# The first pair of gate samples also by seven block products

## The chip, the cores and the metric

One Trainium2 chip, one core. The metric is the device time of one execution in microseconds, the median of three runs; lower is better.

## The reference

```python
# x: (8, 512, 256); per sample a profile chooses down_w, up_w, ln_g, ln_b
z = relu(x @ Wd + bd);  y = x + z @ Wu + bu
c = layernorm(y) * g + b
c = act_qdq(c)                                  # one scale for the whole tensor: max|c| / 32767
up = act_qdq(c @ lpbq_dequant(w_up).T)          # w_up, w_gate: (768, 256), 4 bits, blocks of 32
gate = act_qdq(c @ lpbq_dequant(w_gate).T)
gate = act_qdq(gate * fixed_qdq_u16(sigmoid(gate)))
o = act_qdq(gate * up)
return x + o @ lpbq_dequant(w_down).T
```

`act_qdq` rounds to integers by a scale taken from the maximum of the whole tensor, so every such step is a point that all samples must reach before any goes on.

## The kernel before

The samples are eight tiles of 512 positions. Each tile passes down and up projection, statistics, normalising and a transposition to `c`, which stays in `ubuf`; the gate weights are rounded by VectorE at the start and transposed by TensorE. When the maximum of `c` is known (`global_max` on VectorE, `spread_max` on TensorE), the first two tiles are rounded by VectorE and multiplied plainly: 6 output blocks x 2 contractions x 2 tiles = 24 products of 128x128 by 512 columns. The other six tiles are rounded by GpSimd and go in pairs by seven block products instead of eight, a step being three products; these need sums of the rounded tiles (`sum_c`) and of the gate weights (`sum_gate_weights`), made by GpSimd. Then come the maximum of the gates, the up projection, and the rest. A product in f32 is two records in the trace, a transposition one.

Of the kernel before, what the change touches and what calls it, by code (L numbers as in the profile page):

```python
# [5 lines left out]
P = 128  # L6
# [4 lines left out]
ALU = mybir.AluOpType  # L11
ACT = mybir.ActivationFunctionType
# [12 lines left out]
def adaln_ffn_kernel(nc, x, x_turned, profile, down_w, down_b, up_w, up_b, ln_g, ln_b, w_gate, w_up, w_down, out):  # L25
# [33 lines left out]
    HS = S // 2  # L59
    GPLAIN = 2  # L60
    GPAIRS = range(1, T // 2)
    GSTEPS = ("P2", "P1", "P6", "P5", "P3", "P7", "P4")
# [21 lines left out]
    with ExitStack() as ctx:  # L84
# [199 lines left out]
        cround, cq_ok, cround2, cq2_ok = (sem(n) for n in ("cround", "cq_ok", "cround2", "cq2_ok"))  # L284
        gsum_ok, gsumw_ok, gprod_ps, gcopy_sb, gadd_ok = (sem(n) for n in ("gsum_ok", "gsumw_ok", "gprod_ps", "gcopy_sb", "gadd_ok"))
        pair_ps = sem("pair_ps")
# [29 lines left out]
        def gsum(p, m):  # L316

            if p < T // 2 - 1:
                return gsum_at[p - 1][:, S * (m - 1):S * m]
            return wnat[0][:, S * (m - 1):S * m] if m < 4 else gint[:, :, :].rearrange("p a n -> p (a n)").bitcast(F32)[:, 0:S]  # L320
# [4 lines left out]

        gsumw = gbuf[:, WN:TI]
        gtemp = wdeq[0]

        def gdone(p, step, unit=GUNITS - 1):

            return GUNITS * (len(GSTEPS) * (p - 1) + GSTEPS.index(step)) + unit + 1

        def gcopied(p, step, unit=GUNITS - 1):
            return NGCOPY * (p - 1) + GUNITS * GCOPIES.index(step) + unit + 1

        GADDS = ("o11", "o11", "o11", "o12", "o22")

        def gadded(p, name, unit=GUNITS - 1):
            return NGADD * (p - 1) + GADDS.index(name) + 1 + (unit if name == "o11" else 0)
        assert IC * HC == 12  # L340
# [93 lines left out]
        def _(pool):  # L434
# [18 lines left out]
            def quantise_weight(m):  # L453
# [10 lines left out]
                pool.tensor_tensor(fine, fine, s, ALU.mult).then_inc(wdeq_ok, 1)  # L464

            add_bias(0)
            add_bias(1)
            for t, n, lo, hi in STAT_PARTS:
                pool.wait_ge(var_ok, n + 1)
                pool.tensor_tensor(rstd[:, t % 2, lo:hi], rstd[:, t % 2, lo:hi], half_neg[:, lo:hi], ALU.pow).then_inc(pow_ok, 1)  # L470
                pool.wait_ge(pow_ok, n + 1)

                pool.tensor_tensor(nmr[:, t % 2, lo:hi], nmean[:, t % 2, lo:hi], rstd[:, t % 2, lo:hi], ALU.mult).then_inc(rstd_ok, 1)  # L473
                if t + 2 < T:
                    add_bias(t + 2)
                if t == T - 1:
                    pool.wait_ge(rstd_ok, n + 1)
                    pool.wait_ge(c_ps, T - 2)
                    for q in range(lo, hi):
                        ins = pool.tensor_scalar(yn[t % 2][:, H * q:H * (q + 1)], ys[t % 2][:, H * q:H * (q + 1)],  # L480
                                                 rstd[:, t % 2, q:q + 1], nmr[:, t % 2, q:q + 1], ALU.mult, ALU.add)
                    ins.then_inc(yn2_ok, 1)

            def round_c(t):

                n = 2 * (t - GPLAIN)
                ct = ubuf[:, TE * t:TE * (t + 1)]
                pool.tensor_scalar(ct, ct, col(INV_C), INT_ROUND, ALU.mult, ALU.add).then_inc(cround2, 1)
                pool.wait_ge(cround2, t - GPLAIN + 1)
                pool.tensor_scalar(ct, ct, -INT_ROUND, 1.0, ALU.add, ALU.mult).then_inc(cq2_ok, 1)  # L490

            def sum_c(p):

                pool.wait_ge(cq2_ok, 2 * p)
                n = 4 * (p - 1)
                pool.tensor_tensor(gsum(p, 1), gx(p, 1, 0), gx(p, 1, 1), ALU.add).then_inc(gsum_ok, 1)
# [5 lines left out]

            def sum_gate_weights():

                w = {(k, c): wgT[:, I * k + I // 2 * c:I * k + I // 2 * (c + 1)] for k in range(2) for c in range(2)}
                ws = [gsumw[:, I // 2 * m:I // 2 * (m + 1)] for m in range(4)]
                pool.wait_ge(pair_sb, 3)
                pool.tensor_tensor(ws[0], w[0, 1], w[0, 0], ALU.subtract).then_inc(gsumw_ok, 1)
                pool.wait_ge(gsumw_ok, 1)
                pool.tensor_tensor(ws[1], w[1, 1], ws[0], ALU.subtract).then_inc(gsumw_ok, 1)  # L510
                pool.tensor_tensor(ws[2], w[1, 1], w[0, 1], ALU.subtract).then_inc(gsumw_ok, 1)
                pool.wait_ge(gsumw_ok, 2)
                pool.tensor_tensor(ws[3], w[1, 0], ws[1], ALU.subtract).then_inc(gsumw_ok, 1)

            pool.wait_ge(cq_ok, HC + 1)
            round_c(2)
            round_c(3)
            sum_c(1)
            sum_gate_weights()
            quantise_weight(1)  # L520
# [73 lines left out]
        def _(act):  # L594
# [65 lines left out]

            def copy_gate(t):

                for q in range(NPAIR):
                    act.wait_ge(pair_ps, NPAIR * t + q + 1)
                    act.wait_ge(max_bc, 1)
                    act.activation(gbuf[:, bass.ds(TI + TI * t + 2 * S * q, 2 * S)], ps[:, 2 * q:2 * q + 2, :],  # L666
                                   ACT.Copy).then_inc(pair_sb, 1)

            act.wait_ge(wT_ps, 1)
            for b in range(NPAIR):  # L670
                act.activation(wgT[:, 4 * P * b:4 * P * (b + 1)], ps[:, b, :], ACT.Copy).then_inc(pair_sb, 1)
            for t in range(GPLAIN):
                copy_gate(t)

            def copy_products(p, step):
# [4 lines left out]
                for unit in range(GUNITS):  # L680
                    act.wait_ge(gprod_ps, gdone(p, step, unit))
                    if step == "P7" and p > 1 and unit == 0:
                        act.wait_ge(gadd_ok, gadded(p - 1, "o22"))
                    act.activation(to[:, S * unit:S * (unit + 1)], ps[:, bank + unit, :], ACT.Copy).then_inc(gcopy_sb, 1)  # L684
# [114 lines left out]
        def _(dve):  # L799
# [129 lines left out]

            for c in range(HC):  # L930
                ct = ubuf[:, S * c:S * (c + 1)]
# [7 lines left out]

            def take_gmax(t):  # L940
                for q in range(NPAIR):
                    dve.wait_ge(pair_sb, 3 + NPAIR * t + q + 1)
                    reduce_abs(mx[:, bass.ds(NPAIR * t + q, 1)],
                               gbuf[:, bass.ds(TI + TI * t + 2 * S * q, 2 * S)]).then_inc(gmax_ok, 1)

            def take_top(n, source):
                dve.reduce_max(top[:, n:n + 1], source, AX.X).then_inc(gtop_ok, 1)

            for t in range(GPLAIN):
                take_gmax(t)  # L950
                take_top(t, gtile(t))
                if t == 0:
                    weight_scales(2)

            def add_gate(p, name):

                o = GPLAIN + (GUNITS + 3) * (p - 1)
                if name == "o11":
# [19 lines left out]
            def take_gate_max(p, name):  # L978
# [3 lines left out]
                else:  # L982
                    dve.wait_ge(gadd_ok, gadded(p, name))
                n = GPLAIN * IC // 2 + 4 * (p - 1) + 2 * i + c
                reduce_abs(mx[:, n:n + 1], gtile(2 * p + i, c)).then_inc(gmax_ok, 1)

            def take_gate_top(p):
                n = GPLAIN + (GUNITS + 3) * (p - 1) + GUNITS + 2
                take_top(n, gtile(2 * p + 1, 0))

            for p in GPAIRS:
                add_gate(p, "o11")
                take_gate_max(p, "o11")
                if p > 1:
                    take_gate_top(p - 1)
                add_gate(p, "o12")
                take_gate_max(p, "o12")
# [229 lines left out]
        def _(pe):  # L1227
# [69 lines left out]
            transpose_y(T - 3)  # L1297

            def turn_weight(m, lo, hi, bank):

# [30 lines left out]
            spread_max()  # L1331
            keep_clock(WARM[3])
            pe.wait_ge(pair_sb, 3)

            def project(wT, position, counted, pairs=range(NPAIR), by_chunks=False, last=False):

                for q in pairs:
                    pe.wait_ge(pair_sb, NPAIR * counted + q + 1)
                    for j in (2 * q, 2 * q + 1):
                        for c in range(HC):  # L1340
                            if by_chunks and j == 0:
                                pe.wait_ge(cq_ok, c + 1)
                            ins = pe.matmul(ps[:, j, :], wT[:, I * c + P * j:I * c + P * (j + 1)],  # L1343
# [3 lines left out]
                    ins.then_inc(pair_ps, 1)  # L1347

            project(wgT, 0, 0, by_chunks=True)
            pe.wait_ge(cq_ok, HC + 1)  # L1350
            project(wgT, 1, 1)

# [10 lines left out]
            def gate_product(p, step):  # L1363
# [5 lines left out]
                if step in ("P5", "P6", "P7", "P3"):  # L1369
                    pe.wait_ge(gsum_ok, 4 * p)  # L1370
                    pe.wait_ge(gsumw_ok, 4)
                else:
                    pe.wait_ge(cq2_ok, 2 * p)
                for unit in range(GUNITS):
                    if step in ("P2", "P1"):
                        if p == 1:
                            pe.wait_ge(pair_sb, 3 + NPAIR * (GPLAIN - 1) + (bank + unit) // 2 + 1)
                        elif step == "P2":
# [129 lines left out]
```

## Time and profile before

| | before |
|---|---|
| median of 3 runs | 338.02 us (337.37 to 338.18) |
| profiled execution | 338.12 us, span 336.3 us |
| TensorE busy | 301.2 us (90%) |
| VectorE busy | 281.1 us (84%) |
| ScalarE busy | 190.6 us (57%) |
| GpSimd busy | 151.5 us (45%) |
| TensorE in the chain that ended last | 68% |
| granted clock of TensorE, 55 to 140 us | 1.00 |

The span is one execution as the profiler saw it. Shares of busy time are averages over stages; the chain that ended last tells which engine a stretch waits for.

### The profile page before, as it was taken

Reading aid. Unit: us, or ns where it says so; the run is one execution under the profiler, and the core shown is the slowest. Engines: PE = TensorE matmul, PEld = TensorE weight load, DVE = VectorE, ACT = ScalarE, POOL = GpSimd, SP = SyncE. Lnnn points to the kernel's source line nnn. Section 1 sums busy time; section 2 is a strip of 40 time slices with the busy share of each in tenths; the row PEclk is TensorE's granted clock in tenths of the full one; section 3 lists DMA queues with packets and bytes.
Section 4 is the critical chain, followed back from the end, with each engine's and each line's share of the span. In section 5 each row is a group of like instructions: output and inputs, shape, how many; then the busy total and the mean of one; then the engine's idle time right before and its main releaser. Section 6 shows DMA issues by size and latency. Waiting matters only on the chain.

```text
span 336.3 us, 2916 instructions
## 1 busy us (share of the span) xinstructions
PE 301.2 (90%) x898; PEld 156.4 (47%) x898; DVE 281.1 (84%) x359; ACT 190.6 (57%) x199; POOL 151.5 (45%) x105
## 2 busy tenths in 40 slices
PE   7979998999999999999999999930079999999996
PEld 7646677444444445344444444410077444444443
DVE  1968998869689584988999989999999997999933
ACT  1049877132646455379999978899984720403100
POOL 0467763599999500033347009999785000000000
PEclk9999999999999999999999999995569999999999
DMA  7999800000000000004407100055753006133212
GB/s 257 340 379 384 300 1 3 0 0 0 0 2 0 0 1 0 0 2 187 187 16 311 47 0 0 1 204 213 265 194 125 0 24 228 43 129 108 82 43 95
DMA packets 14031, 35.06 MB, mean 104 GB/s; under 512 B 1321, under 2 KB 7233, under 8 KB 13249
## 3 DMA queue, kind: packets, MB, share of 16 engines
q1 hardware_dynamic: 13088, 33.58, 26.8%
q10 hardware_dynamic: 928, 1.31, 1.1%
q8 instruction: 6, 0.10, 0.1%
q14 instruction: 9, 0.07, 0.1%
HBM read 24.40 MB, written 10.49 MB: 104 GB/s over the span
## 4 chain that ended last, share of the span: by engine, by line
PE 68%; DVE 19%; issue 5%; ACT 4%; DMA 2%; POOL 1%; SPq 0%; DVEq 0%; ACTq 0%; POOLq 0%
PE ps L1343 28%; PE ps L1398 14%; PE ps L1469 9%; PE ps L1442 6%; PE ps L1242 4%; PE ps L1252 4%; DVE mx L809 3%; DVE gint L1099 2%; DVE wuT L1099 2%; ACT ps L763 2%; DVE gbuf L1170 2%; DMA gbuf<-in_L_cond_ln_b 2%; DVE gbuf L1147 2%; PE ps L1263 1%; DVE wuT L1133 1%
## 5 line engine op out<-in xcount | busy, mean ns | idle before, releaser
L1343 PE MATMUL ps<-ubuf,wuT 128*128 (+1 forms) x192 | 83.0, 593 | 0.0
L1343 PEld LDWEIGHTS ps<-ubuf,wuT 128*128 128x128 f32 x192 | 36.2, 190 | 45.2 <-issue 44.4
L1231 PE MATMUL ps<-ident 128*128 128x128 f32 x132 | 21.0, 325 | 24.8 <-DVE mx L1099 22.6
L809 DVE TENSOR_REDUCE mx<-ubuf 128x1 f32<-128x1024 f32 (+1 forms) x31 | 35.0, 1178 | 0.4 <-ACT ubuf L704 0.3
L809 DVE TENSOR_REDUCE mx<-gbuf 128x1 f32<-128x1536 f32 (+1 forms) x18 | 27.9, 1566 | 5.2 <-ACT gbuf L666 4.9
L1398 PE MATMUL ps<-ubuf,gbuf 128*128 128x512 f32 x72 | 32.0, 594 | 0.3 <-ACT gbuf L666 0.3
L1231 PEld LDWEIGHTS ps<-ident 128*128 128x128 f32 x132 | 19.8, 235 | 26.6 <-DVE mx L1099 23.0
L561 POOL TENSOR_SCALAR gbuf<-gbuf,sc 128x3072 int16<-128x3072 f32 (+1 forms) x9 | 22.9, 2544 | 17.8 <-DVE sc L829 17.0
L684 ACT ACTIVATE gbuf<-ps 128x512 f32<-128x512 f32 x36 | 21.5, 597 | 16.5 <-PE ps L1398 16.4
L704 ACT ACTIVATE ubuf<-ps 128x1024 f32<-128x1024 f32 x24 | 23.2, 1011 | 2.7 <-PE ps L1343 2.7
L1170 DVE SCALAR_TENSOR_TENSOR gbuf<-ps,sc,gbuf 128x512 f32<-128x512 f32 (+1 forms) x23 | 16.4, 723 | 9.5 <-PE ps L1469 9.5
L448 POOL TENSOR_TENSOR gbuf<-gbuf 128x1024 f32<-128x1024 f32 x8 | 18.9, 2365 | 11.3 <-DMA gbuf<-in_L_cond_up_b 11.3
L1398 PEld LDWEIGHTS ps<-ubuf,gbuf 128*128 128x128 f32 x72 | 13.5, 190 | 17.3 <-issue 15.8
L535 POOL TENSOR_SCALAR gint<-gbuf,sc 128x1536 int16<-128x1536 f32 (+1 forms) x3 | 5.9, 1976 | 34.8 <-DVE sc L829 29.1
L1343 PE MATMUL ps<-ubuf,gbuf 128*128 128x512 f32 x48 | 20.8, 594 | 0.7 <-DVE ubuf L933 0.7
L1442 PE MATMUL ps<-ubuf,wdT 128*128 128x512 f32 (+1 forms) x52 | 20.8, 561 | 0.4 <-ACT ubuf L776 0.4
L1398 PE MATMUL ps<-gbuf 128*128 128x512 f32 x48 | 20.9, 592 | 0.0
L1469 PE MATMUL ps<-gbuf 128*128 128x512 f32 (+1 forms) x48 | 19.0, 542 | 0.3 <-DVE gbuf L1170 0.3
L763 ACT ACTIVATE ps<-ubuf,sc 128x1536 int32<-128x1536 f32 x12 | 18.2, 1535 | 1.4 <-DVE mx L1099 1.0
L624 ACT ACTIVATE gbuf<-gbuf,ubuf 128x256 f32<-128x256 f32 x28 | 14.6, 590 | 7.7 <-POOL ubuf L473 7.7
L1252 PE MATMUL ps<-gbuf 128*128 128x256 f32 x64 | 16.1, 395 | 2.7 <-issue 1.6
L574 POOL TENSOR_SCALAR ubuf<-ubuf,sc 128x3072 int16<-128x3072 f32 (+1 forms) x7 | 17.2, 2462 | 2.6 <-ACT ps L763 2.4
(157 smaller groups left out, 580.8 us busy)
## 6 DMA issues: line engine op xcount, KB each, us to landing
up_spill<-ubuf SPq DMA_DIRECT2D x4, 1536.0 KB, 5.0
gbuf<-in_x SPq DMA_DIRECT2D x8, 512.0 KB, 8.2
ubuf<-in_x_turned SPq DMA_DIRECT2D x7, 512.0 KB, 8.8
ubuf<-up_spill SPq DMA_DIRECT2D x2, 1536.0 KB, 9.0
gbuf<-up_spill SPq DMA_DIRECT2D x4, 768.0 KB, 5.1
out<-gbuf SPq DMA_DIRECT2D x11, 256.0 KB, 2.0
gbuf<-in_x_turned SPq DMA_DIRECT2D x4, 512.0 KB, 4.1
gbuf<-in_x_turned SPq DMA_DIRECT2D x8, 256.0 KB, 3.4
```

What stands on the lines that cost most here:

```text
L561: pool.tensor_scalar(h16[:, 2 * TI * t + lo:2 * TI * t + hi], gtile(t)[:, lo:hi], col(K_H), -1.0, ALU.mult, ALU.mult)\
L684: act.activation(to[:, S * unit:S * (unit + 1)], ps[:, bank + unit, :], ACT.Copy).then_inc(gcopy_sb, 1)
L704: act.activation(ubuf[:, o:o + 2 * S], ps[:, 2 * q:2 * q + 2, :], ACT.Copy).then_inc(pair_sb, 1)
L763: act.activation(ua[n % 2].bitcast(I32), half_of(t, half), ACT.Abs, scale=col(K_U)).then_inc(uabs_ok, 1)
L809: return dve.tensor_reduce(o, i, axes, ALU.max, apply_absolute_value=True)
L1170: dve.scalar_tensor_tensor(to[:, lo:hi], ps[:, source, lo:hi], col(S_O), x[:, lo:hi], ALU.mult, ALU.add)\
L1231: pe.matmul(ps[:, bank, 0:P], ident[:, :], ident[:, :], start=k == 0, stop=k == n - 1)
L1252: ins = pe.matmul(ps[:, YB + 2 * (t % 2) + q // 2, H * (q % 2):H * (q % 2 + 1)], zT[t % 2][:, P * q:P * (q + 1)], wu[t], start=True, stop= ...
L1343: ins = pe.matmul(ps[:, j, :], wT[:, I * c + P * j:I * c + P * (j + 1)], ubuf[:, bass.ds(TE * position + S * c, S)], start=c == 0, stop=c ...
L1398: pe.matmul(ps[:, bank + unit, :], w, moving, start=fresh, stop=True, skip_group_check=not fresh).then_inc(gprod_ps, 1)
L1442: ins = pe.matmul(ps[:, 2 * s + c, a:b], wdT[:, H * j + P * c:H * j + P * (c + 1)], oq32[s][:, S * j + a:S * j + b], start=j == a == 0, st ...
L1469: ins = pe.matmul(ps[:, bank, lo:hi], weights[name](i), operand(p, name)[:, S * i + lo:S * i + hi], start=fresh and i == 0, stop=i == IC / ...
```

## The change

The first two tiles become a pair like the others (`GPLAIN = 0`). Their sums are made by GpSimd as soon as VectorE has rounded both tiles, ahead of the rounding of tiles 2 and 3. The four sums of gate weights are no longer made from the transposed weights after the first pair's sums: GpSimd makes them from the untransposed weights, one during the statistics and three behind them, into `wuT`, which is still free; TensorE transposes them behind the spread of the maximum, in place of five warm-up products, and ScalarE copies them. The halves of the first tile are rounded in reverse order, since the first step needs the second half. Waits for sums become finer.

```diff
-    GPLAIN = 2
-    GPAIRS = range(1, T // 2)
+    GPLAIN = 0
+    GPAIRS = range(T // 2)
...
+            def sum_gate_weights(m):
+
+                one, two = {0: (gate_nat(0, 1), gate_nat(0, 0)), 1: (gate_nat(1, 1), gate_sum(0)),
+                            2: (gate_nat(1, 1), gate_nat(0, 1)), 3: (gate_nat(1, 0), gate_sum(1))}[m]
+                if m in (1, 3):
+                    pool.wait_ge(gsumn_ok, m)
+                pool.tensor_tensor(gate_sum(m), one, two, ALU.subtract).then_inc(gsumn_ok, 1)
...
+                if t == T - 3:
+                    pool.wait_ge(wdeq_ok, 1)
+                    sum_gate_weights(0)
...
+            for m in range(1, 4):
+                sum_gate_weights(m)
...
             def sum_c(p):
 
-                pool.wait_ge(cq2_ok, 2 * p)
-                n = 4 * (p - 1)
+                pool.wait_ge(cq2_ok, 2 * p) if p else pool.wait_ge(cq_ok, HC + 1)
+                if p == 2:
+                    pool.wait_ge(gprod_ps, gdone(0, "P7"))
+                n = 4 * p
...
-            pool.wait_ge(cq_ok, HC + 1)
+            sum_c(0)
             round_c(2)
             round_c(3)
             sum_c(1)
-            sum_gate_weights()
             quantise_weight(1)
...
-            for t in range(GPLAIN):
-                copy_gate(t)
+            for b in range(NPAIR):
+                act.wait_ge(gsumT_ps, b + 1)
+                act.activation(gsumw[:, 4 * P * b:4 * P * (b + 1)], ps[:, SUM_BANK + b, :], ACT.Copy).then_inc(gsumw_ok, 1)
...
-            for c in range(HC):
+            for c in reversed(range(HC)):
...
-            for t in range(GPLAIN):
-                take_gmax(t)
-                take_top(t, gtile(t))
-                if t == 0:
-                    weight_scales(2)
...
-                if p > 1:
+                if p > 0:
                     take_gate_top(p - 1)
+                if p == 1:
+                    weight_scales(2)
...
+            def turn_gate_sums():
+
+                for n in range(IC * HC):
+                    if n % 4 == 0:
+                        pe.wait_ge(gsumn_ok, min((n + 3) // GUNITS, HC * 2 - 1) + 1)
+                    ins = pe.transpose(ps[:, SUM_BANK + n // 4, P * (n % 4):P * (n % 4 + 1)], wuT[:, P * n:P * (n + 1)], ident[:, :])
+                    if n % 4 == 3:
+                        ins.then_inc(gsumT_ps, 1)
...
             spread_max()
-            keep_clock(WARM[3])
+            turn_gate_sums()
             pe.wait_ge(pair_sb, 3)
...
-            project(wgT, 0, 0, by_chunks=True)
-            pe.wait_ge(cq_ok, HC + 1)
-            project(wgT, 1, 1)
...
                 if step in ("P5", "P6", "P7", "P3"):
-                    pe.wait_ge(gsum_ok, 4 * p)
-                    pe.wait_ge(gsumw_ok, 4)
+                    pe.wait_ge(gsum_ok, 4 * p + {"P6": 2, "P5": 2, "P3": 3, "P7": 4}[step])
+                    pe.wait_ge(gsumw_ok, NPAIR)
+                elif p:
+                    pe.wait_ge(cq2_ok, 2 * p)
                 else:
-                    pe.wait_ge(cq2_ok, 2 * p)
+                    pe.wait_ge(cq_ok, {"P2": 1, "P1": 2, "P4": HC + 1}[step])
```

## Rows read from the trace of the kernel before

**Rows 1.** Chain that ended last, 57 to 105 us: start us, us, what.

```profile
57.50 0.49 PE ps L1329 x2
...
59.82 20.85 PE ps L1343 x48
...
81.78 22.58 PE ps L1398 x52
104.36 0.87 PE ps L1309 x8
```

**Rows 2.** Timeline of GpSimd, 53 to 73 us: start, duration, line, idle before.

```profile
53.07 1.10 POOL L480 TENSOR_SCALAR gbuf<-gbuf,ubuf 128x256 f32<-128x256 f32 x2
62.02 1.12 POOL L488 TENSOR_SCALAR ubuf<-ubuf,sc 128x1024 f32<-128x1024 f32 x1 [7.86 <-DVE ubuf L936]
...
67.94 1.27 POOL L498 TENSOR_TENSOR gbuf<-gbuf,ubuf 128x512 f32<-128x512 f32 x1
...
71.73 1.01 POOL L508 TENSOR_TENSOR gbuf<-gbuf 128x384 f32<-128x384 f32 x1
```

More of the change, by code:

```diff
@@ L284, in adaln_ffn_kernel @@
         cround, cq_ok, cround2, cq2_ok = (sem(n) for n in ("cround", "cq_ok", "cround2", "cq2_ok"))
-        gsum_ok, gsumw_ok, gprod_ps, gcopy_sb, gadd_ok = (sem(n) for n in ("gsum_ok", "gsumw_ok", "gprod_ps", "gcopy_sb", "gadd_ok"))
+        gsum_ok, gsumn_ok, gsumT_ps, gsumw_ok, gprod_ps, gcopy_sb, gadd_ok = (
+            sem(n) for n in ("gsum_ok", "gsumn_ok", "gsumT_ps", "gsumw_ok", "gprod_ps", "gcopy_sb", "gadd_ok"))
         pair_ps = sem("pair_ps")
@@ L318, in gsum @@
             if p < T // 2 - 1:
-                return gsum_at[p - 1][:, S * (m - 1):S * m]
+                return gsum_at[p % 2][:, S * (m - 1):S * m]
             return wnat[0][:, S * (m - 1):S * m] if m < 4 else gint[:, :, :].rearrange("p a n -> p (a n)").bitcast(F32)[:, 0:S]
@@ L326, in adaln_ffn_kernel, with gate_nat, gate_sum @@
         gsumw = gbuf[:, WN:TI]
+        def gate_nat(k, c):
+            return wdeq[0].rearrange("p (j k n) -> p j k n", j=IC, k=HC)[:, GUNITS * c:GUNITS * (c + 1), k, :]
+        def gate_sum(m):
+            return wuT[:, I // 2 * m:I // 2 * (m + 1)].rearrange("p (j n) -> p j n", n=P)
+        SUM_BANK = GUNITS + 1
         gtemp = wdeq[0]
         def gdone(p, step, unit=GUNITS - 1):
-            return GUNITS * (len(GSTEPS) * (p - 1) + GSTEPS.index(step)) + unit + 1
+            return GUNITS * (len(GSTEPS) * p + GSTEPS.index(step)) + unit + 1
         def gcopied(p, step, unit=GUNITS - 1):
-            return NGCOPY * (p - 1) + GUNITS * GCOPIES.index(step) + unit + 1
+            return NGCOPY * p + GUNITS * GCOPIES.index(step) + unit + 1
         GADDS = ("o11", "o11", "o11", "o12", "o22")
         def gadded(p, name, unit=GUNITS - 1):
-            return NGADD * (p - 1) + GADDS.index(name) + 1 + (unit if name == "o11" else 0)
+            return NGADD * p + GADDS.index(name) + 1 + (unit if name == "o11" else 0)
         assert IC * HC == 12
@@ L482, in _ @@
                     ins.then_inc(yn2_ok, 1)
+            for m in range(1, 4):
+                sum_gate_weights(m)
             def round_c(t):
-                n = 2 * (t - GPLAIN)
                 ct = ubuf[:, TE * t:TE * (t + 1)]
                 pool.tensor_scalar(ct, ct, col(INV_C), INT_ROUND, ALU.mult, ALU.add).then_inc(cround2, 1)
-                pool.wait_ge(cround2, t - GPLAIN + 1)
+                pool.wait_ge(cround2, t - 1)
                 pool.tensor_scalar(ct, ct, -INT_ROUND, 1.0, ALU.add, ALU.mult).then_inc(cq2_ok, 1)
             def sum_c(p):
-                pool.wait_ge(cq2_ok, 2 * p)
-                n = 4 * (p - 1)
+                pool.wait_ge(cq2_ok, 2 * p) if p else pool.wait_ge(cq_ok, HC + 1)
+                if p == 2:
+                    pool.wait_ge(gprod_ps, gdone(0, "P7"))
+                n = 4 * p
                 pool.tensor_tensor(gsum(p, 1), gx(p, 1, 0), gx(p, 1, 1), ALU.add).then_inc(gsum_ok, 1)
@@ L501, in sum_c @@
                 pool.tensor_tensor(gsum(p, 3), gx(p, 0, 0), gx(p, 1, 0), ALU.subtract).then_inc(gsum_ok, 1)
[L503 to L513, printed above, removed]
-            pool.wait_ge(cq_ok, HC + 1)
+            sum_c(0)
             round_c(2)
@@ L659, in copy_weights @@
                                    ACT.Copy).then_inc(wT_sb, 1)
[L661 to L667, printed above, removed]
             act.wait_ge(wT_ps, 1)
@@ L681, in copy_products @@
                     act.wait_ge(gprod_ps, gdone(p, step, unit))
-                    if step == "P7" and p > 1 and unit == 0:
+                    if step == "P7" and p > 0 and unit == 0:
                         act.wait_ge(gadd_ok, gadded(p - 1, "o22"))
@@ L938, in _ @@
             weight_scales(1)
[L940 to L944, printed above, removed]
             def take_top(n, source):
                 dve.reduce_max(top[:, n:n + 1], source, AX.X).then_inc(gtop_ok, 1)
-            for t in range(GPLAIN):
-                take_gmax(t)
-                take_top(t, gtile(t))
-                if t == 0:
-                    weight_scales(2)
             def add_gate(p, name):
-                o = GPLAIN + (GUNITS + 3) * (p - 1)
+                o = (GUNITS + 3) * p
                 if name == "o11":
@@ L983, in take_gate_max @@
                     dve.wait_ge(gadd_ok, gadded(p, name))
-                n = GPLAIN * IC // 2 + 4 * (p - 1) + 2 * i + c
+                n = 4 * p + 2 * i + c
                 reduce_abs(mx[:, n:n + 1], gtile(2 * p + i, c)).then_inc(gmax_ok, 1)
             def take_gate_top(p):
-                n = GPLAIN + (GUNITS + 3) * (p - 1) + GUNITS + 2
+                n = (GUNITS + 3) * p + GUNITS + 2
                 take_top(n, gtile(2 * p + 1, 0))
@@ L1331, in _, with project @@
             spread_max()
-            keep_clock(WARM[3])
+            turn_gate_sums()
             pe.wait_ge(pair_sb, 3)
-            def project(wT, position, counted, pairs=range(NPAIR), by_chunks=False, last=False):
+            def project(wT, position, counted, pairs=range(NPAIR), last=False):
                 for q in pairs:
@@ L1340, in project @@
                         for c in range(HC):
-                            if by_chunks and j == 0:
-                                pe.wait_ge(cq_ok, c + 1)
                             ins = pe.matmul(ps[:, j, :], wT[:, I * c + P * j:I * c + P * (j + 1)],
@@ L1369, in gate_product @@
                 if step in ("P5", "P6", "P7", "P3"):
-                    pe.wait_ge(gsum_ok, 4 * p)
-                    pe.wait_ge(gsumw_ok, 4)
+                    pe.wait_ge(gsum_ok, 4 * p + {"P6": 2, "P5": 2, "P3": 3, "P7": 4}[step])
+                    pe.wait_ge(gsumw_ok, NPAIR)
+                elif p:
+                    pe.wait_ge(cq2_ok, 2 * p)
                 else:
-                    pe.wait_ge(cq2_ok, 2 * p)
+                    pe.wait_ge(cq_ok, {"P2": 1, "P1": 2, "P4": HC + 1}[step])
                 for unit in range(GUNITS):
                     if step in ("P2", "P1"):
-                        if p == 1:
-                            pe.wait_ge(pair_sb, 3 + NPAIR * (GPLAIN - 1) + (bank + unit) // 2 + 1)
+                        if p == 0:
+                            if step == "P2" and unit:
+                                pe.wait_ge(gsumw_ok, unit)
                         elif step == "P2":
```

## The prediction

> Between the spread of the first maximum and the end of the gate projection, TensorE sets the pace: the chain of waits runs over its products with hardly a gap [rows 1]. The 48 records of the plain first pair are 24 products and take 20.85 us, 0.87 each; the 52 records (26 products) behind them take 22.58, again 0.87.
>
> Removed: 24 products become 7 steps of 3, so 3 x 0.87 = 2.6 us go. The plain pair ends at 80.67 and the next stretch starts at 81.78 with one product of the second pair already done, so that pair in effect starts at 80.9, 0.25 us late, because it waits for ScalarE's wide copies of the last banks. Copies by bank should take away that gap: 2.85 us together.
>
> Added on TensorE are 12 transposes of the sums. Eight cost 0.87 us [rows 1], so twelve take 1.3 us. They stand behind the spread, which ends at 57.99, and finish near 59.3, before the first rounded chunk releases the product at 59.82. They replace warm-up products and cost nothing.
>
> The risk is GpSimd [rows 2]. It is idle from 54.2 to 62.0, so three sums of about 1.0 us end near 57.4, in time. The sums of the first pair can start at 62.02, and two of 1.27 us give the operand of the third step at about 64.7; TensorE gets there at 59.82 + 6 x 0.87 = 65.0. It fits by 0.3 us. Later GpSimd work starts about 1 us later, with several us of slack. VectorE's tail follows TensorE's last gate product, and the up projection starts behind it, so I expect the gain to reach the end.
>
> The strongest way to a slower time: the sums, read with strides, hold up VectorE's maximum and rounding by 2 us, and the late operands stop TensorE between the first steps by another 2.5 us, giving about 339.5 us.
>
> I predict 335.2 us, range 333.9 to 337.0; faster 0.84, same 0.11, slower 0.05.

## The result, and the profile after

The changed kernel took 335.45 us (median of 5 runs, 334.01 to 336.38); the kernel before, run beside it, took 337.5 us (337.37 to 338.18). The ratio is 0.9911 with a 95% interval of 0.9887 to 0.9935, some 3.0 us. Ratios in this text are the recorded ones, over executions in the fast state alone (beside the experiments two of the kernel before, at a lower granted clock, took 473.87 and 549.5 us), and are not the quotients of the printed medians, which here lie 2.05 us apart. The profiled execution, the slowest of the five, took 336.38 us with a span of 333.4 us; before, 338.12 us with a span of 336.3 us. The line numbers are those of the changed kernel: its products of the gate projection are L1397 (before, L1343 and L1398), its spread of a maximum L1331 (before, L1329).

The page of the changed kernel gives busy time by engine, and the engines' shares of the chain that ended last:

```profile
PE 296.0 (89%) x894; PEld 153.8 (46%) x894; DVE 281.8 (85%) x366; ACT 195.0 (59%) x211; POOL 160.7 (48%) x109
...
PE 66%; DVE 19%; issue 6%; ACT 4%; DMA 2%; SPq 1%; POOL 1%; DVEq 0%; ACTq 0%; POOLq 0%
```

ScalarE does 4.4 us more and GpSimd 9.2 us more than before, and neither counts for more in the chain. The chain itself, from the first spread of a maximum to the second (start, us, what):

```profile
58.03 0.49 PE ps L1331 x2
...
60.35 41.44 PE ps L1397 x96
101.79 0.87 PE ps L1311 x8
102.66 18.03 PE ps L1397 x42
...
139.14 0.49 PE ps L1331 x2
```

This answers to [rows 1]: 24 plain products, a piece of ScalarE's copying with one product of the second pair beside it, and 26 products have become one unbroken stretch of 48 products. The measure that the experiments below use is the stretch from the start of the first spread to the start of the second. Before, these lie at 57.50 and 141.71 us, 84.21 us apart; now at 58.03 and 139.14 us, 81.11 us apart. So 3.10 us are gone there. Outside it little differs: the first spread came 0.53 us later in this execution, and from the second spread to the end of the span there are 194.3 us instead of 194.6. The 0.53 us do not come from the moved sums: they are there already at VectorE's operation that the two chains show at 39.30 us before and 39.82 us now, ahead of the first sum of gate weights at 46.70 us; from there to the spread it is 18.20 us before and 18.21 us now.

Where the 3.10 us lie can be read from the same rows. From the first product to the first transposes of the next weights, the chain before ran from 59.82 to 104.36 us, 44.54 us; now it runs from 60.35 to 101.79 us, 41.44 us. The difference is 3.10 us. All of the gain is made there, and all of it is kept to the second spread.

The timeline of the changed kernel around the first spread (start, duration, line, operation; in brackets idle time and what ended it):

```profile
46.70 1.00 POOL L481 TENSOR_TENSOR wuT<-ubuf 128x384 f32<-128x384 f32 x1
...
56.69 1.00 POOL L481 TENSOR_TENSOR wuT<-ubuf,wuT 128x384 f32<-128x384 f32 x1
...
58.34 1.47 PE L1297 MATMUL ps<-ident,wuT 128*128 128x128 f32 x12
...
58.98 1.57 ACT L676 ACTIVATE gbuf<-ps 128x512 f32<-128x512 f32 x3 [1.14 <-PE ps L1297]
...
59.26 0.49 DVE L935 TENSOR_SCALAR ubuf<-ubuf,sc 128x512 f32<-128x512 f32 x1
59.78 0.43 DVE L936 TENSOR_SCALAR ubuf<-ubuf 128x512 f32<-128x512 f32 x1
...
60.35 5.39 PE L1397 MATMUL ps<-ubuf,gbuf 128*128 128x512 f32 x12 [0.53 <-DVE ubuf L936]
...
62.53 1.27 POOL L519 TENSOR_TENSOR gbuf<-ubuf 128x512 f32<-128x512 f32 x1 [4.84 <-DVE ubuf L939]
...
63.88 1.27 POOL L521 TENSOR_TENSOR gbuf<-gbuf,ubuf 128x512 f32<-128x512 f32 x1
...
65.58 10.46 PE L1397 MATMUL ps<-gbuf 128*128 128x512 f32 x24
```

The last sum of gate weights ends at 57.69 us, ahead of the spread; twelve transposes of the sums (L1297) take 1.47 us and are done at 59.81; ScalarE's copies end at 60.55. The first product waits for VectorE's rounding alone, 2.32 us behind the start of the spread, just as before (57.50 to 59.82). The operand of the third step is ready at 65.15 us, and that step follows the two before it without a wait.

### The profile page after: what moved, and what is told of

Read it like the earlier page. It is cut to its first block, busy times and chain, and to the rows that moved or that the text cites. A ratio compares the mean times of both kernels' runs of the same rounds, so it can differ in the third digit from the quotient of the medians.

```text
span 333.4 us, 2935 instructions
## 1 busy us (share of the span) xinstructions
PE 296.0 (89%) x894; PEld 153.8 (46%) x894; DVE 281.8 (85%) x366; ACT 195.0 (59%) x211; POOL 160.7 (48%) x109
## 4 chain that ended last, share of the span: by engine, by line
PE 66%; DVE 19%; issue 6%; ACT 4%; DMA 2%; SPq 1%; POOL 1%; DVEq 0%; ACTq 0%; POOLq 0%
PE ps L1343 22%; PE ps L1397 20%; PE ps L1468 9%; PE ps L1441 6%; PE ps L1245 3%; DVE mx L812 3%; PE ps L1235 3%; DVE gint L1092 2%; DVE wuT L1092 2%; ACT ps L766 2%; DMA gbuf<-in_L_cond_down_w 2%; DVE gbuf L1163 2%; DVE gbuf L1140 2%; PE ps L1256 1%; DVE wuT L1126 1%
## 5 line engine op out<-in xcount | busy, mean ns | idle before, releaser
L1343 PE MATMUL ps<-ubuf,wuT 128*128 (+1 forms) x192 | 83.0, 593 | 0.0
L1343 PEld LDWEIGHTS ps<-ubuf,wuT 128*128 128x128 f32 x192 | 36.2, 190 | 45.2 <-issue 44.3
L687 ACT ACTIVATE gbuf<-ps 128x512 f32<-128x512 f32 x48 | 28.7, 597 | 22.8 <-PE ps L1397 22.7
L1224 PE MATMUL ps<-ident 128*128 128x128 f32 x122 | 18.7, 318 | 24.8 <-DVE mx L1092 22.5
L1397 PE MATMUL ps<-ubuf,gbuf 128*128 128x512 f32 x90 | 39.7, 593 | 0.5 <-DVE ubuf L936 0.5
L1397 PE MATMUL ps<-gbuf 128*128 128x512 f32 x72 | 31.4, 592 | 0.0
L1224 PEld LDWEIGHTS ps<-ident 128*128 128x128 f32 x122 | 17.7, 229 | 26.0 <-DVE mx L1092 23.0
L812 DVE TENSOR_REDUCE mx<-gbuf 128x1 f32<-128x1536 f32 x16 | 27.7, 1750 | 0.4
L1397 PEld LDWEIGHTS ps<-ubuf,gbuf 128*128 128x128 f32 x90 | 16.9, 190 | 21.3 <-issue 20.4
L457 POOL TENSOR_TENSOR gbuf<-gbuf 128x1024 f32<-128x1024 f32 x8 | 20.2, 2521 | 9.8 <-DMA gbuf<-in_L_cond_up_b 9.7
L1245 PE MATMUL ps<-gbuf 128*128 128x256 f32 x64 | 17.2, 416 | 4.9 <-issue 3.5
L1397 PEld LDWEIGHTS ps<-gbuf 128*128 128x128 f32 x72 | 13.6, 190 | 16.7 <-issue 16.5
```

Source lines behind the costliest of these rows:

```text
L812: return dve.tensor_reduce(o, i, axes, ALU.max, apply_absolute_value=True)
L1224: pe.matmul(ps[:, bank, 0:P], ident[:, :], ident[:, :], start=k == 0, stop=k == n - 1)
L1245: ins = pe.matmul(ps[:, YB + 2 * (t % 2) + q // 2, H * (q % 2):H * (q % 2 + 1)], zT[t % 2][:, P * q:P * (q + 1)], wu[t], start=True, stop= ...
L1397: pe.matmul(ps[:, bank + unit, :], w, moving, start=fresh, stop=True, skip_group_check=not fresh).then_inc(gprod_ps, 1)
```

## Experiments

Four kernels ran on one chip beside the kernel before, whose median there was 338.75 us.

**Three products put back.** The first pair gets a step of three products more, with all else as changed:

```diff
                     gate_product(p, step)
+                    if p == 0 and step == "P4":
+                        for unit in range(GUNITS):
+                            pe.matmul(ps[:, SUM_BANK + 2, :], wgT[:, P * unit:P * (unit + 1)], gx(0, 0, 0), start=True, stop=True)
```

> The changed kernel, with three products added behind the last step of the first pair, into a bank of PSUM that is free there; their results are used by nobody. So the first pair has 24 products again, and all else of the change stays. Theory A (TensorE sets the pace, so each product removed is time removed): the stretch from the first spread of a maximum to the second grows by 3 x 0.86 = 2.6 us, from 81.1 to 83.7 us, and the kernel takes about 338 us. Rival B (the gain came from GpSimd's and VectorE's work being moved, and the products were not what the stretch waited for): the stretch stays near 81.1 us and the kernel near 335.4 us.

It took 337.31 us, ratio to the kernel before 0.9982 (0.9952 to 1.0013): clear of the changed kernel's 0.9911, and not to be told from the kernel before. Its chain (the added products are L1404):

```profile
56.41 0.49 PE ps L1331 x2
...
58.73 18.27 PE ps L1397 x42
77.00 2.57 PE ps L1404 x6
79.57 23.17 PE ps L1397 x54
...
140.10 0.49 PE ps L1331 x2
```

From spread to spread it is 83.69 us, 2.58 more than in the changed kernel, and the added row costs 2.57. Theory A holds, rival B falls: each product there costs its full time. What is left against the kernel before, 84.21 - 83.69 = 0.52 us, isn't due to the number of products.

**The sums alone.** The kernel before, with the new way of making the sums of gate weights, while the first pair stays plain. It needs one wait, as the sums pass through two banks that the plain products use:

```diff
+            for m in range(1, 4):
+                sum_gate_weights(m)
...
-            sum_gate_weights()
...
-            keep_clock(WARM[3])
+            turn_gate_sums()
...
-            project(wgT, 0, 0, by_chunks=True)
+            project(wgT, 0, 0, pairs=range(NPAIR - 1), by_chunks=True)
+            pe.wait_ge(gsumw_ok, 2)
+            project(wgT, 0, 0, pairs=range(NPAIR - 1, NPAIR))
```

> The kernel before, with the other part of the change alone: the sums of gate weights are made by GpSimd from the untransposed weights, transposed behind the spread of the maximum and copied by ScalarE; the first two tiles are still multiplied plainly by 24 products. Theory A: nothing of what is moved lay on the path, so the stretch from spread to spread stays at 84.2 us within 0.3 us, and the time is that of before within 0.3%. Rival B (four sums taken out of GpSimd's busy stretch at 72 to 76 us are what shortens it): the stretch falls to about 81 to 82.5 us, and the kernel becomes 2 to 3 us faster.

It took 338.61 us, ratio 1.0007 (0.9984 to 1.0030). Its chain (plain products L1364, the copy by ScalarE L675, block products L1421):

```profile
58.03 0.49 PE ps L1350 x2
...
60.35 20.85 PE ps L1364 x48
...
81.23 1.03 ACT gbuf L675
...
82.31 22.58 PE ps L1421 x52
...
142.24 0.49 PE ps L1350 x2
```

The stretch is 84.21 us, that of the kernel before to the hundredth. Moving the sums gains nothing by itself; the piece of ScalarE's copying between the two runs of products is still there. This kernel and the one with three products put back have the same 24 products and the same way of making the sums, and differ by 0.52 us: that is the break between the plain pair and the next.

**The sums from the transposed weights, early.** The changed kernel, with the old way of making the sums, placed where GpSimd is idle:

```diff
-            for m in range(1, 4):
-                sum_gate_weights(m)
+            sum_gate_weights()     # as before: from wgT, behind pool.wait_ge(pair_sb, 3)
...
             sum_c(0)
...
-            turn_gate_sums()
+            keep_clock(WARM[3])
```

> The changed kernel, with the sums of gate weights made as before from the transposed weights, but at once behind their copies, in GpSimd's idle time ahead of the first pair's sums; no transposes and copies of sums, the five warm-up products are back. Four sums of 1.0 us from about 57.9 us on end near 62.0, and the first pair's sums can start at 62.5. Theory A (only the number of products counts as long as operands come in time; the layout is one way among others): the stretch stays at 81.1 us within 0.4 us. Rival C (GpSimd's sums beside VectorE's reciprocal and rounding hold them up, as the 0.25 us operation on the weight scales took 0.60 to 0.89 us beside GpSimd; so the layout is needed): the first product starts 0.5 to 1.5 us later behind the spread, the stretch is 81.6 to 83 us.

It took 337.07 us, ratio 0.9951 (0.9923 to 0.9979). From its timeline:

```profile
56.15 0.99 POOL L497 TENSOR_TENSOR gbuf<-gbuf 128x384 f32<-128x384 f32 x1 [3.24 <-ACT gbuf L673]
...
57.22 0.99 POOL L499 TENSOR_TENSOR gbuf<-gbuf 128x384 f32<-128x384 f32 x1
...
57.48 1.01 DVE L932 TENSOR_SCALAR ubuf<-ubuf,sc 128x512 f32<-128x512 f32 x1
58.17 1.17 POOL L500 TENSOR_TENSOR gbuf<-gbuf 128x384 f32<-128x384 f32 x1
58.53 1.10 DVE L933 TENSOR_SCALAR ubuf<-ubuf 128x512 f32<-128x512 f32 x1
59.31 1.17 POOL L502 TENSOR_TENSOR gbuf<-gbuf 128x384 f32<-128x384 f32 x1
59.55 1.22 DVE L932 TENSOR_SCALAR ubuf<-ubuf,sc 128x512 f32<-128x512 f32 x1
...
59.77 5.39 PE L1384 MATMUL ps<-ubuf,gbuf 128*128 128x512 f32 x12 [1.92 <-DVE ubuf L933]
...
64.05 1.26 POOL L521 TENSOR_TENSOR gbuf<-gbuf,ubuf 128x512 f32<-128x512 f32 x1
...
65.36 10.57 PE L1384 MATMUL ps<-gbuf 128*128 128x512 f32 x24 [0.20 <-POOL gbuf L521]
```

and from its chain, the two spreads:

```profile
56.26 0.49 PE ps L1319 x2
...
139.03 0.49 PE ps L1319 x2
```

The rounding operations take 1.01, 1.10 and 1.22 us beside GpSimd's sums, against 0.49, 0.43 and 0.48 us in the changed kernel, where GpSimd is idle at that time. The first product starts 3.51 us behind the spread instead of 2.32, and now the third step waits for the pair's sums as well. The stretch is 82.77 us, 1.66 us longer: 1.19 us at the first product, and 0.47 us at the third step, where TensorE's idle time is 0.20 us. Rival C holds in this: beside the roundings the sums take back 1.66 of the 3.10 us. The first sum started as soon as ScalarE had copied the transposed weights (the 3.24 us in brackets), so sums from these cannot come earlier; the sums from the untransposed weights can. No run puts the sums from the transposed weights behind the roundings instead; each takes 1.0 us, and the third step has some 0.35 us to spare there.

**The pair's sums late.** The changed kernel, with GpSimd's order turned round:

```diff
+            pool.wait_ge(cq_ok, HC + 1)
-            sum_c(0)
             round_c(2)
             round_c(3)
+            sum_c(0)
             sum_c(1)
```

> The changed kernel, with GpSimd rounding tiles 2 and 3 first and making the first pair's sums behind that, as the order was for the later pairs. Rounding two tiles takes GpSimd 4.6 us, so the operand of the third step comes at about 69.7 us instead of 65.1, and TensorE, there at 65.5 us, waits about 4.2 us. Theory A (the order is a needed part; the change fits by 0.3 us only): the stretch grows to about 85 us, and the kernel takes 339 to 340 us, slower than before. Rival D (the steps behind have slack, and TensorE makes up for the wait): the stretch grows by less than 1.5 us.

It took 342.51 us, ratio 1.0111 (1.0055 to 1.0167), slower than the kernel before. Its timeline at the third step:

```profile
68.66 1.26 POOL L521 TENSOR_TENSOR gbuf<-gbuf,ubuf 128x512 f32<-128x512 f32 x1
...
69.98 12.26 PE L1398 MATMUL ps<-gbuf 128*128 128x512 f32 x24 [3.92 <-POOL gbuf L521]
```

the busy times in windows of 4 us around it (window, its length, busy us and instructions of each engine, then TensorE's granted clock and the share and rate of DMA):

```profile
66.00:70.00 4.00, 0.08 (x2) 0.02 (x1) 3.27 (x7) 0.60 (x1) 3.76 (x4) 1.00 0.00 0
70.00:74.00 4.00, 4.00 (x6) 1.68 (x7) 0.00 (x0) 1.20 (x2) 3.91 (x4) 0.57 0.00 0
74.00:78.00 4.00, 4.00 (x11) 1.83 (x10) 0.00 (x0) 2.39 (x4) 3.92 (x4) 1.00 0.00 0
```

and the two spreads in its chain:

```profile
58.35 0.49 PE ps L1332 x2
...
145.34 0.49 PE ps L1332 x2
```

The stretch is 86.99 us, 5.88 longer than in the changed kernel; about 4 us were expected. TensorE waited 3.92 us; about 4.2 had been forecast. Then the granted clock was 0.57 over the next 4 us, that is mostly the lower of its two levels (1.2 GHz of 2.4), and this window held 6 records of products, the next one 11. In the chain, the 84 records behind this wait took 38.01 us; the 84 from the third step on in the kernel with early sums from transposed weights, at full clock, took 36.32. So the clock cost 1.7 us on top of the wait, which the expectation did not have. What is left of the 5.88 us, some 0.26 us, is what a new run of products costs beyond its products (worked out below). None of it is made up later; rival D falls.

## Why the prediction was right

The prediction was 335.2 us, the measured time 335.45 us, and the way to it was the one that had been argued. That the two lie 0.25 us apart is in part luck: the five runs reach from 334.01 to 336.38 us, and the prediction started from 338.02 us, while the median beside the changed kernel was 337.5 us. The sharper measure is the stretch from the start of the spread of the first maximum to the start of the next spread, behind the gate projection: it took 84.21 us before and takes 81.11 us now. So 3.10 us are gone there, where 2.85 had been forecast, 2.6 from products and 0.25 from a gap.

- **The main term, three products fewer, was right.** It was put at 3 x 0.87 = 2.6 us. With three products put back into the changed kernel, and nothing else altered, the stretch grew from 81.11 to 83.69 us, by 2.58 us. TensorE sets the pace there, and this is the main cause of the outcome: 2.6 us of the 3.1 that the stretch lost.
- **The break behind the plain pair was mis-sized.** It was put at 0.25 us and is worth 0.52 us: with the same 24 products and the same way of making sums, the stretch is 84.21 us with a plain pair and 83.69 us with steps of three. In the kernel before, one product of the second pair followed the plain pair at once; then TensorE stood still until ScalarE's copy of two banks (L666) was done, as the list of TensorE's waits between 50 and 140 us has it (us in total, times, longest):

```profile
PE ps L1398 <- ACT gbuf L666: 0.3, 1, 0.3
```

To two digits the wait is 0.26 us, so the idle time had been read rightly. The step that was off took 0.87 us, the mean over a run, as the price of a product; that mean already holds what a new run costs, so the break was priced at its idle time alone. Inside an unbroken run 42 records take 18.03 us, so a product of two records costs 0.86 us; the 48 records of the plain pair then need 20.6 us and took 20.85, the 52 behind them 22.3 and took 22.58. Each new run thus has some 0.25 us beyond its products. A break costs that as well as the idle time: 0.26 + 0.25 = 0.51 us, which agrees with the 0.52. It agrees with two other waits too: one of 0.20 us cost 0.47, and one of 3.92 us cost 5.88, of which 1.7 us were a lower clock. What the 0.25 us consist of was not looked into.

- **The work moved to other engines cost nothing, as forecast.** The transposes of the sums took 1.47 us, not the 1.3 estimated from rows, and were done 0.54 us before the first product. The new way of making the sums alone, with a plain first pair, left the stretch at 84.21 us and the time at a ratio of 1.0007 (0.9984 to 1.0030). So it is not a gain by itself, only what makes room for the shorter pair. One size was off without harm: GpSimd's later work was to start about 1 us later, but it begins to round the fifth tile at 87.68 us instead of 84.44, 2.7 us later counted from the first product. Both tiles of that pair are rounded at 92.16 us, and TensorE gets to them at about 60.35 + 84 x 0.429 = 96.4 us.
- **The narrow margin was real.** The operand of the third step was forecast to be ready 0.3 us before TensorE needs it; it was ready at 65.15 us, and TensorE comes there at 60.35 + 12 x 0.43 = 65.5 us. With the pair's sums made behind the rounding of two more tiles, TensorE waited 3.92 us there, then ran at a lower clock, and the kernel took 342.51 us, 1.1% more than the kernel before.
- **The danger named, that GpSimd's sums hold up VectorE, is real for the rounding, and the change avoids it by when the sums run.** The forecast's way to a slower time was that the sums, read with strides, hold up VectorE's maximum and rounding by 2 us. The maximum they did not hold up: three of the four sums run from 54.65 to 57.69 us, and the last two maxima of `c` beside them take 1.81 us, as they did before (first line before, second now):

```profile
55.43 1.81 DVE L809 TENSOR_REDUCE mx<-ubuf 128x1 f32<-128x1024 f32 x2
55.96 1.81 DVE L812 TENSOR_REDUCE mx<-ubuf 128x1 f32<-128x1024 f32 x2
```

The rounding they do hold up where they fall beside it. With the sums made from the transposed weights while VectorE rounds, single roundings took 1.01 to 1.22 us instead of 0.43 to 0.49, and the stretch grew by 1.66 us. In the changed kernel the sums end at 57.69 us and the first rounding starts at 59.26 us.

- **The end.** VectorE's two last maxima start at 135.47 us and the second spread at 139.14 us, 3.67 us apart; before, 138.03 and 141.71 us, 3.68 us apart. The tail followed, and so did the rest of the kernel (194.3 us behind the second spread, 194.6 before).

The Trainium skill, "SBUF — State Buffer", section "Who interferes with whom", says that VectorE and GpSimd share one pair of ports, which one instruction has to itself to its end, so that the other waits, and that an operation of the `tensor_scalar` kind can be one that takes the pair. The trace agrees: beside sums of 0.99 to 1.17 us, roundings (`TENSOR_SCALAR` in the trace) of 0.43 to 0.49 us took 1.01 to 1.22. It shows the longer times, not the ports.

## What to carry to other kernels

Where one engine runs without gaps, count its instructions: a step taken away is worth its full time if every operand still comes before it is needed, and an operation that makes this possible pays nothing by itself. When preparing work is moved into another engine's idle time, look at what its neighbours do in those microseconds, since an idle engine is not a free one: here sums in GpSimd's idle time, but beside VectorE's roundings, cost 1.66 us. And price an instruction by its spacing inside an unbroken run: what a run has beyond that is the price of a break.

## What the runs showed of the hardware that had not been expected

A wait of 3.92 us on TensorE cost 5.88 us: behind it the granted clock was 0.57 over 4 us, then 1.00 again, and the products took 1.7 us longer; the other 0.26 us are what a new run of products costs.

The stage ahead of the first spread varies between executions: in the six profiled ones (before, changed, and the four experiments) the first spread starts between 56.26 and 58.35 us. All but 0.03 us of this is made in the first 40 us: from VectorE's operation that each chain shows at 38.05 to 40.12 us to the spread it is 18.20 to 18.23 us in all six, with the sums in the old place and in the new. So the stretch between the two spreads shows the effect more sharply than the times do. In the two executions with the earliest spread (56.26 and 56.41 us) the chain does not begin with a load of parameters by DMA, as it does in the other four; whether that load makes the difference stays open.
